# A two-layer local-attention kernel: input loaded ahead of the weights, 64 keys in the first tile of layer two, three weight remainders made by GpSimd, all orders rewritten

## The chip, the cores and the metric

One Trainium2 chip, all 8 cores, one program. The time is the device time in microseconds of the slowest core. Each core works on half a sequence (4 sequences, two cores each) and no core speaks to another.

## What is computed

The reference takes x of 4 x 1024 x 128 and is, cut to what matters:

```
n   = layernorm(x)
a   = attention in blocks of 32 tokens, 16 heads of 8, rotary, causal, projected by Wout   (of n)
y   = n
for layer in 0, 1:
    h = shift_token(y); q, k, v = split(h @ wqkv[layer])          # 8 heads of 64
    q, k = l2norm, rotary_xpos
    y = y + local_attention(q, k, v; windows of 64, each with the window before) @ wo[layer]
    h = layernorm(shift_token(y)); u, g = split(h @ w1 + b1); y = y + (u * gelu(g)) @ w2 + b2
out = x + sigmoid(y) * a * y
```

The last line as the kernel computes it: the attention result is halved, multiplied by the stream, and by tanh(y/2) + 1.

## The kernel before

Features lie on the partitions. A core holds 640 tokens in 5 tiles of 128 (some lie ahead of its own half, since each layer looks 66 tokens back); ten steps `i` = 0 to 9 are the 5 tiles of layer one and the 5 of layer two. Input is loaded and normalised in chunks of 128, 256 and 256 tokens (`ICHUNKS`).

Each engine runs a list of steps in a fixed order, written out as text (`PE_STEPS`, `ACT_STEPS`, `DVE_STEPS`, `POOL_STEPS`); a step is `name:number`. Engines meet through semaphores only, so a step that waits holds all behind it on its engine. SP's queue issues the loads, in the order of its code, and later the copies of V between partition halves. The eight PSUM banks are given out by tables (`B_Q`, `B_K` and so on); a step that takes a bank waits for its last readers.

The start: VectorE's `constants` fills a matrix of 1/128, loads bring an identity, and VectorE makes the centring matrix; until there is work TensorE runs `warm` matmuls of no use to the result. For each chunk: `n_centre` (TensorE), `n_square` (ScalarE), `n_variance` (TensorE), `n_logarithm`, `n_inverse` (ScalarE), `n_scale` (VectorE), and `n_shift` (ScalarE), which copies the chunk to `R[0]` with the upper 64 features one token later.

The projections of the layers run in three passes of a 1-pass fp32 form: the input is split into a high and a low part (`input_high`, `input_low`, VectorE, L1056 and L1061) and each third of the weights as well (`wqkv_high`, ScalarE, L829; `wqkv_low`, VectorE, L1005). `project` multiplies high by high, high by low and low by high, each of 512 columns.

```
mm(out_, l_hi, r_hi, True, False)
mm(out_, l_hi, r_lo, False, False)
return mm(out_, l_lo, r_hi, False, True)
```

In the first tile of a layer only a few queries are needed: `q_project:0` and `q_project:5` take 64 and 32 tokens, plain fp32 from the unsplit weights, with groups of heads stacked on the partitions. Keys are made for all 128 tokens.

A tile then goes: `q_square`, `k_square` (ScalarE), `q_sum`, `k_sum` (VectorE), `q_multiply`, `k_multiply` (VectorE, two passes each: cosine and sine tables, L1072 to L1074, L1093 to L1095), `q_add`, `k_add` (GpSimd, L1263, L1275), `norm_floor`, `norm_log`, `norm_inverse` (ScalarE), `q_scale`, `k_scale` (GpSimd, L1269, L1280), `q_turn`, `k_turn` (TensorE transposes, L506), `q_copy`, `k_copy` (ScalarE), `scores`, `maxima` and `subtract` (VectorE, L1102, L1112), `p_turn`, `exps`, `values`, `normalise`, `o_turn`, `o_copy`, `output`, `x_add`, and then the feed-forward part by chunks (`f_...`). The block attention (`a_project`, `a_multiply`, `a_rotate`, `a_expand`, `a_scores` ...) runs between these. GpSimd also scales the rotary tables of a layer (`tables`, L1236, L1239).

Of the kernel before, what the change touches and what calls it, by code (L numbers as in the profile page):

```python
# [101 lines left out]
B_S = (7, 0, 2, 0, 3, 5, 7, 6, 5, 1, 6, 4, 5, 1, 7, 1, 0, 2, 3, 1)
B_PT = (1, 5, 2, 0, 2, 4, 0, 2, 7, 2, 0, 7, 0, 1, 0, 5, 7, 2, 3, 5)
B_O = (1, 0, 3, 2, 3, 7, 0, 5, 6, 5)
B_OT = (1, 0, 7, 2, 4, 0, 4, 5, 3, 7)
B_Y = (2, 6, 1, 0, 4, 3, 4, 4, 1, 7)

B_FSTAT = (0, 2, 5, 4, 1, 7)
B_FUP = (7, 2, 1, 6, 3, 0, 7, 6, 3, 7, 1, 7, 3, 2, 6, 0, 7, 3)
B_FY = (0, 0, 3, 6, 6, 0)  # L110
# [3 lines left out]
    warm:0 warm:1 warm:2 warm:3 n_centre:0 warm:4 n_variance:0 warm:5 warm:6 warm:7 warm:8 warm:9 warm:10 warm:11  # L114
    warm:12 warm:13 warm:14 warm:15 warm:16 warm:17 warm:18 k_project:0 q_project:0 n_centre:1 n_centre:2
    n_variance:1 n_variance:2 a_project:0 a_project:1 a_project:2 a_values:0 a_project:3 a_project:4 a_project:5
    a_project:6 a_project:7 q_project:1 k_project:1 k_project:2 q_project:2 q_project:3 a_project:8 k_project:3
    q_turn:0 v_project:0 v_project:1 k_turn:0 a_project:9 a_project:10 q_turn:1 v_project:2 k_project:4 k_turn:1
    scores:0 a_project:11 v_project:3 a_values:1 q_project:4 p_turn:0 scores:1 p_turn:1 q_turn:2 q_turn:3 k_turn:2
    values:0 v_project:4 k_turn:3 scores:2 o_turn:0 scores:3 p_turn:2 k_turn:4 p_turn:3 output:0 values:1 q_turn:4  # L120
    p_turn:4 p_turn:5 o_turn:1 scores:4 a_scores:0 values:2 output:1 p_turn:6 p_turn:7 o_turn:2 f_centre:0
    a_turn:0 values:3 f_variance:0 a_output:0 output:2 o_turn:3 a_scores:1 f_ups:0 f_ups:1 f_ups:2 output:3
    a_scores:2 p_turn:8 a_out_turn:0 p_turn:9 f_down:0 f_centre:1 values:4 q_project:5 f_variance:1 k_project:5
    q_project:6 a_turn:1 k_project:6 o_turn:4 f_ups:3 f_ups:4 output:4 f_ups:5 q_turn:5 f_centre:2 a_values:2
    a_values:3 f_down:1 f_variance:2 k_turn:5 a_output:1 v_project:5 v_project:6 scores:5 q_project:7 k_turn:6
    k_project:7 q_turn:6 f_ups:6 f_ups:7 f_ups:8 a_out_turn:1 scores:6 p_turn:10 k_project:8 f_down:2 a_turn:2
    q_project:8 p_turn:11 a_out_project:0 v_project:7 p_turn:12 p_turn:13 values:5 k_project:9 v_project:8
    values:6 q_turn:7 k_turn:7 q_project:9 v_project:9 scores:7 o_turn:5 a_output:2 q_turn:8 k_turn:8 o_turn:6
    output:5 scores:8 output:6 a_values:4 q_turn:9 k_turn:9 p_turn:14 p_turn:15 p_turn:16 scores:9 f_centre:3
    values:7 p_turn:17 f_variance:3 p_turn:18 o_turn:7 values:8 p_turn:19 output:7 values:9 f_ups:9 o_turn:8  # L130
    f_ups:10 f_ups:11 a_scores:3 output:8 o_turn:9 f_down:3 f_centre:4 output:9 a_scores:4 f_variance:4 f_centre:5
    a_turn:3 a_out_project:1 f_variance:5 a_turn:4 a_output:3 a_out_turn:2 f_ups:12 a_output:4 f_ups:13 f_ups:14
    f_ups:15 f_ups:16 f_ups:17 f_down:4 a_out_turn:3 a_out_project:2 f_down:5 a_out_turn:4 a_out_project:3
    a_out_project:4
"""
ACT_STEPS = """
    n_square:0 n_logarithm:0 n_inverse:0 n_shift:0 wqkv_high:0 wqkv_high:1 q_square:0 k_square:0 n_square:1
    n_square:2 wqkv_high:2 n_logarithm:1 n_inverse:1 n_logarithm:2 n_inverse:2 n_shift:1 n_shift:2 norm_floor:0
# [3 lines left out]
    q_square:4 exps:0 exps:1 q_copy:2 q_copy:3 k_copy:2 norm_floor:4 v_copy:3 norm_log:4 k_copy:3 norm_inverse:4
    o_copy:0 exps:2 k_copy:4 exps:3 v_copy:4 q_copy:4 exps:4 exps:5 o_copy:1 exps:6 exps:7 f_square:0 a_exps:0
    o_copy:2 f_logarithm:0 f_inverse:0 f_move:0 o_copy:3 f_gate:0 f_gate:1 f_gate:2 exps:8 exps:9 f_square:1
    q_square:5 f_logarithm:1 f_inverse:1 k_square:5 q_square:6 f_move:1 a_exps:1 k_square:6 norm_floor:5 o_copy:4
    norm_log:5 norm_inverse:5 norm_floor:6 f_gate:3 f_gate:4 f_gate:5 f_square:2 norm_log:6 k_copy:5 f_logarithm:2
    a_out_turned:0 q_copy:5 f_inverse:2 norm_inverse:6 v_copy:5 v_copy:6 f_move:2 q_square:7 k_copy:6 k_square:7
    q_copy:6 f_gate:6 norm_floor:7 f_gate:7 f_gate:8 a_out_turned:1 norm_log:7 a_exps:2 norm_inverse:7 q_square:8
    exps:10 exps:11 k_square:8 exps:12 exps:13 v_copy:7 k_square:9 v_copy:8 q_copy:7 norm_floor:8 norm_log:8
    k_copy:7 norm_inverse:8 q_square:9 v_copy:9 norm_floor:9 o_copy:5 q_copy:8 k_copy:8 norm_log:9 norm_inverse:9  # L150
    a_kept:0 o_copy:6 q_copy:9 k_copy:9 exps:14 exps:15 f_square:3 exps:16 exps:17 f_logarithm:3 o_copy:7
# [9 lines left out]
    q_multiply:1 k_sum:1 k_multiply:1 a_multiply:8 q_sum:2 q_multiply:2 k_sum:2 k_multiply:2 q_multiply:3 k_sum:3
    a_multiply:9 q_sum:3 maxima:0 maxima:1 subtract:0 subtract:1 a_multiply:10 a_multiply:11 k_multiply:3
    a_spread:1 k_sum:4 q_sum:4 q_multiply:4 k_multiply:4 normalise:0 maxima:2 subtract:2 maxima:3 subtract:3
    maxima:4 maxima:5 subtract:4 subtract:5 x_add:0 normalise:1 maxima:6 maxima:7 subtract:6 subtract:7 maxima:8
    a_maxima:0 maxima:9 normalise:2 a_subtract:0 x_add:1 subtract:8 subtract:9 wqkv_low:3 normalise:3 f_scale:0
    a_normalise:0 x_add:2 a_maxima:1 wqkv_low:4 a_subtract:1 wqkv_low:5 f_hidden:0 f_hidden:1 f_hidden:2 x_add:3
    a_maxima:2 a_subtract:2 f_add:0 input_high:3 input_low:3 normalise:4 q_multiply:5 f_scale:1 q_sum:5 k_sum:5
    q_sum:6 q_multiply:6 k_sum:6 k_multiply:5 x_add:4 f_hidden:3 f_hidden:4 f_hidden:5 a_spread:2 k_multiply:6
    f_add:1 input_high:4 a_spread:3 input_low:4 f_scale:2 maxima:10 maxima:11 subtract:10 subtract:11
# [1203 lines left out]
```

## Time and profile before

| | us |
|---|---|
| median of 3 runs | 140.41 (140.02 to 140.51) |
| profiled execution, its own time | 140.66 |
| span of its slowest core (core 3) | 138.9 |
| spans of the 8 cores | 134.9 to 138.9 |

The profiled execution is 1.76 us longer than its longest span (start and end of the program), and 0.25 us longer than the median. Spans and rows are of one execution; a row names its core where it isn't core 3.

### The profile page before, as it was taken

To read this page: it belongs to the slowest core of one execution; us is meant where nothing else is said; L and a number is where in the kernel's file an instruction comes from. 1 tells how busy PE (TensorE), PEld (TensorE's weight loads), DVE (VectorE), ACT (ScalarE), POOL (GpSimd) and SP (SyncE) were. 2 spreads that over 40 slices of the span, in tenths; PEclk is the share of its full clock that TensorE was granted. 3 is DMA by queue.
4 is the path that set the end of the run, shared out by engine and by line. 5 is a ranking of instruction groups with operands and counts; after the bars stand their busy time and mean duration, and the time that the engine had idled before them with its cause. 6 is when DMAs were issued, how large, how long until landed. Compare 5 with 4: busy or idle time off the path is not lost.

```text
span 138.9 us, 4574 instructions; the slowest of 8 cores (134.9 to 138.9 us)
## 1 busy us (share of the span) xinstructions
PE 126.8 (91%) x1690; PEld 103.5 (75%) x1690; DVE 110.8 (80%) x252; ACT 90.3 (65%) x206; POOL 59.2 (43%) x67
## 2 busy tenths in 40 slices
PE   5695699998999999999998989999999999989970
PEld 5593478766887989798686858778789888967760
DVE  1063996999999799699898989999999756674683
ACT  3161965999683535695499679868645487269950
POOL 2045455999989960022128363447990000000000
PEclk9999969999999999999999999999999999999998
DMA  3799994051021020000000040004300000000001
GB/s 42 256 269 315 296 287 185 2 117 38 5 58 26 20 62 0 5 0 5 2 0 5 0 111 11 0 0 107 92 5 0 5 0 5 0 5 0 7 24 57
DMA packets 5621, 8.41 MB, mean 61 GB/s; under 512 B 608, under 2 KB 3040, under 8 KB 5600
## 3 DMA queue, kind: packets, MB, share of 16 engines
q1 hardware_dynamic: 5600, 8.12, 21.0%
q8 instruction: 14, 0.23, 0.6%
q14 instruction: 7, 0.06, 0.1%
HBM read 5.71 MB, written 0.28 MB: 43 GB/s over the span
## 4 chain that ended last, share of the span: by engine, by line
PE 75%; DVE 8%; issue 5%; ACT 4%; POOL 3%; DMA 2%; SPq 0%; DVEq 0%; ACTq 0%; POOLq 0%
PE ps L497 59%; PE ps L506 16%; DMA x_in<-in_xT 2%; DVE lsplit L1061 1%; DVE R L1179 1%; POOL kr L1275 1%; ACT gel L947 1%; DVE nt L1084 1%; POOL qr L1263 1%; DVE kcos L1095 1%; DVE ksin L1093 1%; POOL kr L1280 1%; DVE hid L1170 1%; DVE A_OUT L1195 1%; DVE vexp L1032 1%
## 5 line engine op out<-in xcount | busy, mean ns | idle before, releaser
L497 PE MATMUL ps<-wqkv,lsplit 128*128 128x512 f32 x84 | 25.2, 425 | 2.5 <-issue 1.7
L497 PEld LDWEIGHTS ps<-wqkv,lsplit 128*128 128x128 f32 x84 | 14.7, 192 | 6.5 <-issue 2.9
L1263 POOL TENSOR_TENSOR qr<-qcos,qsin 128x512 f32<-128x512 f32 (+2 forms) x10 | 11.4, 1144 | 13.4 <-DVE qcos L1074 13.4
L908 ACT ACTIVATE pT<-ps 128x512 f32<-128x512 f32 (+2 forms) x20 | 10.2, 546 | 8.7 <-PE ps L506 6.4
L1275 POOL TENSOR_TENSOR kr<-kcos,ksin 128x512 f32<-128x512 f32 x10 | 13.2, 1320 | 5.9 <-DVE kcos L1095 5.9
L497 PE MATMUL ps<-fh,w 128*128 128x256 f32 (+7 forms) x72 | 13.3, 328 | 0.1
L786 ACT ACT_TABLE_LOAD x10 | 12.8, 1283 | 0.9 <-PEq L1365 0.7
L1102 DVE TENSOR_REDUCE smax<-ps 128x4 f32<-128x512 f32 (+2 forms) x20 | 11.8, 615 | 0.7 <-PE ps L497 0.7
L1112 DVE TENSOR_TENSOR prob<-ps,smax 128x512 f32<-128x512 f32 (+2 forms) x20 | 11.8, 618 | 0.3
L497 PEld LDWEIGHTS ps<-fh,w 128*128 128x128 f32 (+1 forms) x72 | 10.3, 178 | 1.4 <-issue 0.5
L1269 POOL TENSOR_TENSOR qr<-qr,rnorm 128x512 f32<-128x512 f32 (+2 forms) x10 | 9.6, 957 | 3.3 <-ACT rnorm L876 3.3
L497 PE MATMUL ps<-oT,wo 128*128 128x128 f32 (+2 forms) x80 | 11.0, 280 | 0.0
L1280 POOL TENSOR_TENSOR kr<-kr,rnorm 128x512 f32<-128x512 f32 x10 | 10.4, 1045 | 1.0 <-ACT rnorm L876 0.8
L853 ACT ACTIVATE sq<-ps 128x512 f32<-128x512 f32 (+2 forms) x10 | 5.4, 541 | 8.1 <-PE ps L497 8.1
L497 PEld LDWEIGHTS ps<-oT,wo 128*128 128x128 f32 x80 | 9.9, 191 | 0.8 <-issue 0.4
L506 PE MATMUL ps<-const,prob 128*128 128x128 f32 x70 | 10.5, 278 | 0.0
L497 PE MATMUL ps<-V,pT 128*64 128x65 f32 (+1 forms) x160 | 10.3, 225 | 0.0
L497 PE MATMUL ps<-kT,qT 64*64 64x128 f32 (+1 forms) x288 | 9.4, 269 | 0.0
L497 PEld LDWEIGHTS ps<-VB,pT 128*64 128x64 f32 x128 | 8.1, 137 | 1.7 <-issue 1.6
L1254 POOL TENSOR_TENSOR kexp<-kR,const 128x512 f32<-128x512 f32 (+1 forms) x5 | 4.5, 911 | 10.8 <-PE ps L497 10.8
L497 PEld LDWEIGHTS ps<-V,pT 128*64 128x64 f32 (+1 forms) x160 | 8.9, 134 | 0.3 <-issue 0.3
L497 PE MATMUL ps<-VB,pT 128*64 128x65 f32 x128 | 9.1, 224 | 0.0
(117 smaller groups left out, 312.3 us busy)
## 6 DMA issues: line engine op xcount, KB each, us to landing
VB<-V SPq DMA_DIRECT2D x16, 130.0 KB, 2.3
...
```

Source lines behind the costliest of these rows:

```text
L497: return nc.tensor.matmul(out_, l, r, start=start, stop=stop, skip_group_check=True)
L506: return nc.tensor.matmul(out_, in_, unit, is_transpose=True, start=True, stop=True, skip_group_check=True)
L786: act.add_instruction(mybir.InstLoadActFuncSet(name=nc.get_next_instruction_name(), engine=mybir.EngineType.Activation, act_func_set_id=wh ...
L853: nc.scalar.activation(sq[:, 0, 0:q_width(i)], ps[:, B_Q[i], 0:q_width(i)], ACT.Square).then_inc(l_qsq, 1)
L908: nc.scalar.activation(pT[:, grp, 0:q_chunks(i) * P], ps[:, B_PT[n], 0:q_chunks(i) * P], ACT.Exp).then_inc(l_exp[grp], 1)
L1102: v.tensor_reduce(smax[:, i % 2, PAIRS * grp:PAIRS * grp + nc_], ps[:, B_S[2 * i + grp], 0:nc_ * P].rearrange("p (s k) -> p s k", s=nc_), ...
L1112: v.tensor_tensor(prob[:, i % 2, grp, 0:nc_ * P].rearrange("p (s k) -> p s k", s=nc_), ps[:, B_S[2 * i + grp], 0:nc_ * P].rearrange("p (s ...
L1254: g.tensor_tensor(kexp[:, t % 2, 0:n * P].rearrange("p (b h k) -> p b h k", b=n, h=INGRP), tile(kR, t)[:, P - w:P].rearrange("p (b k) -> p ...
L1263: g.tensor_tensor(qr[:, i % 2, 0:q_width(i)], qcos[:, 0:q_width(i)], qsin[:, 0:q_width(i)], ALU.add).then_inc(l_qadd, 1)
L1269: g.tensor_tensor(q, q, rnorm[:, i % 2, q_norms(i)].unsqueeze(2).broadcast_to([P, q_heads(i), HD]), ALU.mult).then_inc(l_qn, 1)
L1275: g.tensor_tensor(kr[:, i % 2, :], kcos[:], ksin[:], ALU.add).then_inc(l_kadd, 1)
L1280: g.tensor_tensor(hd(kr[:, i % 2, :]), hd(kr[:, i % 2, :]), rnorm[:, i % 2, HEADS:2 * HEADS].unsqueeze(2).broadcast_to([P, HEADS, HD]), AL ...
```

## The change

- Loads: all three chunks of x go ahead of the weights; the first is issued by ScalarE instead of SP. The key tables have one more place (64 columns) for the new narrow tile.
- The split of the first input chunk reads X directly, as two operations of 64 partitions each for the high and for the low part, instead of waiting for `n_shift:0`.
- `constants` is cut in two (`constants`, `centre`), behind `zeros`.
- Layer two's first tile (i = 5) has 64 keys: `k_project:5` is two plain fp32 matmuls of 256 columns from the unsplit weights, and the steps after it (`k_square`, `k_sum`, `k_multiply`, `k_add`, `k_scale`, `k_turn`, `k_copy`) are half as wide.
- The three low parts of layer two's weights are made by GpSimd (`wqkv_rest:3` to `:5`) instead of VectorE (`wqkv_low:3` to `:5`).
- All orders and bank tables are new; there are 20 `warm` steps instead of 19, one of them amid the first layer and two near the end.

```diff
 ACT_STEPS = """
-    n_square:0 n_logarithm:0 n_inverse:0 n_shift:0 wqkv_high:0 wqkv_high:1 q_square:0 k_square:0 n_square:1
-    n_square:2 wqkv_high:2 n_logarithm:1 n_inverse:1 n_logarithm:2 n_inverse:2 n_shift:1 n_shift:2 norm_floor:0
+    n_square:0 n_square:1 n_logarithm:0 n_inverse:0 wqkv_high:0 n_shift:0 n_logarithm:1 n_square:2 n_inverse:1
+    wqkv_high:1 q_square:0 n_shift:1 n_logarithm:2 k_square:0 n_inverse:2 norm_floor:0 wqkv_high:2 q_square:1
+    k_square:1 norm_log:0 norm_inverse:0 n_shift:2 norm_floor:1 q_copy:0 norm_log:1 q_square:2 v_copy:0 masks:0
+    norm_inverse:1 k_square:2 v_copy:1 v_copy:2 k_copy:0 q_square:3 norm_floor:2 norm_log:2 k_square:3 exps:0
...
 DVE_STEPS = """
-    constants:0 zeros:0 n_scale:0 input_high:0 input_low:0 wqkv_low:0 wqkv_low:1 q_multiply:0 k_sum:0 k_multiply:0
-    wqkv_low:2 q_sum:0 n_scale:1 a_spread:0 n_scale:2 a_multiply:0 a_multiply:1 a_multiply:2 input_high:1
-    a_multiply:3 input_low:1 a_multiply:4 input_high:2 a_multiply:5 input_low:2 a_multiply:6 a_multiply:7 q_sum:1
+    zeros:0 constants:0 centre:0 n_scale:0 wqkv_low:0 input_high:0 input_low:0 n_scale:1 wqkv_low:1 input_high:1
+    q_sum:0 input_low:1 k_sum:0 n_scale:2 q_multiply:0 wqkv_low:2 q_sum:1 q_multiply:1 a_spread:0 input_high:2
+    a_multiply:0 a_multiply:1 k_sum:1 a_multiply:2 a_multiply:3 k_multiply:0 input_low:2 a_multiply:4 a_multiply:5
+    a_multiply:6 a_multiply:7 k_multiply:1 q_multiply:2 q_sum:2 k_multiply:2 maxima:0 k_sum:2 maxima:1 subtract:0
...
 POOL_STEPS = """
+    k_add:4 a_rotate:3 k_scale:4 q_add:4 q_scale:4 wqkv_rest:3 a_expand:0 a_rotate:4 a_rotate:5 wqkv_rest:4
+    wqkv_rest:5 tables:2 tables:3 a_expand:1 a_expand:2 a_expand:3 a_expand:4 q_add:5 k_add:5 q_add:6 k_add:6
...
         def table_width(L, which):
-            return (TILES + (L == 1 and which == 0)) * HD
+            return (TILES + (L == 1)) * HD
...
             sp.dma_start(const[:], a["const"]).then_inc(const_in, 16)
-            load_x(0)
+            for c in range(1, NCH):
+                load_x(c)
             load_wqkv(0)
             load_wqkv(1)
             sp.dma_start(vecs[:], a["vecs"]).then_inc(vecs_in, 16)
             load_ltab(0)
             load_ltab(1)
-            for c in range(1, NCH):
-                load_x(c)
             load_wqkv(2)
...
-                project(i, 1, B_K[i], l_k)
+                if i == TILES:
+                    L, w = i // TILES, k_width(i)
+                    pe.wait_ge(wqkv_loaded[3 * L + 1], 16)
+                    pe.wait_ge(f_x, NCH * (L - 1) + 1)
+                    for r in range(P // k_rows(i)):
+                        last = mm(ps[64 * r:64 * r + 64, B_K[i], 0:w], R[2 * L][:, P - k_rows(i):P],
+                                  wqkv_in[:, INNER + w * r:INNER + w * r + w])
+                    last.then_inc(l_k, 1)
...
+            nc.scalar.dma_start(cols(x_in, ICHUNKS[0]), cols(a["xT"], ICHUNKS[0])).then_inc(x_loaded[0], 16)
             load_set(EXP_AND_LN)
...
+                if n == 0:
+                    dve.wait_ge(zeros_made, 1)
+                    dve.wait_ge(n_x, 1)
+                    last = [v.tensor_copy(hi, x) for hi, x in moved(lsplit[0][:, 0])][-1]
+                    last.then_inc(l_hi, 1)
+                    return
...
+            def wqkv_rest(n):
+                L, part = n // 3, n % 3
+                pool.wait_ge(wqkv_hi, n + 1)
+                g.tensor_tensor(third(wqkv[:, L, 1], part), third(wqkv_in, part), third(wqkv[:, L, 0], part).bitcast(F32),
+                                ALU.subtract).then_inc(wqkv_made, 1)
```

## Rows read from the trace of the kernel before

**Rows 1.** The page: busy time of each engine; shares of the chain that ended last.

```profile
PE 126.8 (91%) x1690; PEld 103.5 (75%) x1690; DVE 110.8 (80%) x252; ACT 90.3 (65%) x206; POOL 59.2 (43%) x67
...
PE 75%; DVE 8%; issue 5%; ACT 4%; POOL 3%; DMA 2%; SPq 0%; DVEq 0%; ACTq 0%; POOLq 0%
```

**Rows 2.** Spans and mean granted clock of four cores.

```profile
core 1: 136.4 us, clock 0.994
...
core 3: 138.9 us, clock 0.983
...
core 5: 136.1 us, clock 0.983
core 6: 134.9 us, clock 0.977
```

**Rows 3.** Timelines, first block-attention projection of cores 3, 1, 5, 6 (start, length).

```profile
16.66 0.83 PE L497 MATMUL ps<-X,awt 128*128 128x32 f32 x6 [0.69 <-DVE kcos L1095]
...
15.77 0.83 PE L497 MATMUL ps<-X,awt 128*128 128x32 f32 x6 [0.69 <-DVE kcos L1095]
...
15.50 0.83 PE L497 MATMUL ps<-X,awt 128*128 128x32 f32 x6 [0.69 <-DVE kcos L1095]
...
14.11 0.83 PE L497 MATMUL ps<-X,awt 128*128 128x32 f32 x6 [0.57 <-DVE kcos L1095]
```

**Rows 4.** Windows (busy PE, PEld, DVE, ACT, POOL; clock): core 1, core 5, core 3 twice.

```profile
26.00:30.00 4.00, 3.64 (x23) 2.38 (x25) 4.00 (x8) 3.65 (x9) 4.00 (x5) 1.00 0.44 102
...
26.00:30.00 4.00, 3.84 (x24) 3.03 (x26) 4.00 (x8) 3.55 (x9) 4.00 (x5) 0.81 0.45 102
...
18.00:22.00 4.00, 4.00 (x12) 3.16 (x12) 3.56 (x14) 2.07 (x6) 1.72 (x4) 0.57 0.92 297
22.00:26.00 4.00, 4.00 (x19) 3.05 (x18) 3.08 (x7) 3.58 (x10) 2.91 (x4) 1.00 0.20 74
```

**Rows 5.** Timeline of core 3, first 15 us.

```profile
5.47 0.28 ACT L794 ACTIVATE sq<-ps 128x128 f32<-128x128 f32 x1 [3.45 <-PE ps L497]
...
7.44 0.29 DVE L991 TENSOR_TENSOR X<-sq,ps 128x128 f32<-128x128 f32 x1 [4.29 <-ACT sq L805]
...
9.95 1.84 DVE L1005 TENSOR_TENSOR wqkv<-wqkv_in,wqkv 128x512 fp32r<-128x512 f32 x2
...
13.97 0.42 DVE L1072 TENSOR_TENSOR qsin<-ps,lrot 128x256 f32<-128x256 f32 x1 [2.19 <-ACT sq L853]
```

**Rows 6.** Issue to landing: x of core 3, x of core 6, first weights of core 3.

```profile
DMA to landing us min/median/max: 3.4/6.9/7.2
...
DMA to landing us min/median/max: 2.2/7.0/7.1
...
DMA to landing us min/median/max: 3.7/4.8/7.4
```

**Rows 7.** Groups by line and shape, core 3 (busy us, mean ns).

```profile
L1275 POOL TENSOR_TENSOR kr<-kcos,ksin 128x512 f32<-128x512 f32 x10 | 13.2, 1320 | 5.9 <-DVE kcos L1095 5.9
...
L1084 DVE TENSOR_REDUCE nt<-sq 128x8 f32<-128x512 f32 x10 | 6.8, 676 | 0.0
```

**Rows 8.** Chain in order of time (a turn of four, a projection); timeline, `q_project:0`.

```profile
82.42 0.44 PE ps L506 x4
82.86 0.70 PE ps L497 x3
...
12.76 0.65 PE L497 MATMUL ps<-wqkv_in,R 128*64 128x256 f32 x4
```

**Rows 9.** Timeline of core 3: `a_scores:1`, and TensorE's wait at `q_project:7`.

```profile
58.16 0.27 PE L497 MATMUL ps<-amask,ident_bf 32*32 32x128 bf16 x16
...
81.48 0.94 PE L497 MATMUL ps<-wqkv,lsplit 128*128 128x512 f32 x3 [0.63 <-DVE lsplit L1061]
```

**Rows 10.** Timeline of core 3: GpSimd behind `q_scale:4`, first instruction and `a_expand:2`, six later.

```profile
45.43 0.86 POOL L1236 TENSOR_TENSOR ltab<-ltab,vecs 128x384 f32<-128x384 f32 x1
...
50.87 1.04 POOL L1254 TENSOR_TENSOR kexp<-kR,const 128x512 f32<-128x512 f32 x1 [0.96 <-PE ps L497]
```

More of the change, by code:

```diff
@@ L102 @@
[L102 to L110, printed above, removed]
-PE_STEPS = """
[L114 to L134, printed above, removed]
@@ L142 @@
[L142 to L146, printed above, removed]
@@ L147 @@
[L147 to L151, printed above, removed]
@@ L160 @@
-    a_multiply:3 input_low:1 a_multiply:4 input_high:2 a_multiply:5 input_low:2 a_multiply:6 a_multiply:7 q_sum:1
[L161 to L169, printed above, removed]
@@ L170 @@
-    a_normalise:1 q_multiply:7 k_sum:7 q_sum:7 k_multiply:7 f_hidden:6 f_hidden:7 f_hidden:8 maxima:12 maxima:13
-    f_add:2 input_high:5 subtract:12 subtract:13 input_low:5 k_multiply:8 normalise:5 q_sum:8 k_sum:8 q_multiply:8
-    normalise:6 k_sum:9 k_multiply:9 q_sum:9 q_multiply:9 maxima:14 maxima:15 a_normalise:2 x_add:5 subtract:14
-    subtract:15 maxima:16 subtract:16 maxima:17 a_spread:4 subtract:17 x_add:6 maxima:18 subtract:18 normalise:7
-    maxima:19 subtract:19 f_scale:3 normalise:8 normalise:9 f_hidden:9 x_add:7 f_hidden:10 f_hidden:11 x_add:8
@@ new lines @@
+    a_multiply:0 a_multiply:1 k_sum:1 a_multiply:2 a_multiply:3 k_multiply:0 input_low:2 a_multiply:4 a_multiply:5
+    a_multiply:6 a_multiply:7 k_multiply:1 q_multiply:2 q_sum:2 k_multiply:2 maxima:0 k_sum:2 maxima:1 subtract:0
+    subtract:1 q_sum:3 k_sum:3 k_multiply:3 normalise:0 a_multiply:8 q_multiply:3 q_sum:4 k_multiply:4 k_sum:4
+    a_spread:1 x_add:0 q_multiply:4 maxima:2 maxima:3 subtract:2 a_multiply:9 subtract:3 a_multiply:10 maxima:4
+    a_multiply:11 subtract:4 maxima:5 maxima:6 normalise:1 subtract:5 subtract:6 maxima:7 subtract:7 maxima:8
@@ new lines @@
+    x_add:1 subtract:8 normalise:2 maxima:9 subtract:9 normalise:3 f_scale:0 x_add:2 a_maxima:0 a_maxima:1
+    a_subtract:0 a_subtract:1 f_hidden:0 f_hidden:1 f_hidden:2 a_maxima:2 x_add:3 a_subtract:2 f_add:0
+    input_high:3 input_low:3 normalise:4 q_sum:5 f_scale:1 q_multiply:5 q_sum:6 k_sum:5 q_multiply:6 k_multiply:5
+    k_sum:6 f_hidden:3 f_hidden:4 f_hidden:5 k_multiply:6 x_add:4 f_add:1 a_spread:2 input_high:4 input_low:4
+    a_normalise:0 a_normalise:1 a_spread:3 f_scale:2 k_multiply:7 k_sum:7 q_multiply:7 f_hidden:6 f_hidden:7
@@ new lines @@
+    f_hidden:8 q_sum:7 k_sum:8 k_multiply:8 f_add:2 input_high:5 maxima:10 input_low:5 maxima:11 q_sum:8
+    subtract:10 a_normalise:2 subtract:11 maxima:12 maxima:13 subtract:12 q_multiply:8 subtract:13 normalise:5
+    k_multiply:9 q_multiply:9 q_sum:9 k_sum:9 x_add:5 normalise:6 maxima:14 maxima:15 subtract:14 maxima:16
+    subtract:15 subtract:16 maxima:17 subtract:17 x_add:6 maxima:18 subtract:18 normalise:7 a_spread:4 maxima:19
+    subtract:19 normalise:8 f_scale:3 normalise:9 a_maxima:3 a_subtract:3 f_hidden:9 x_add:7 x_add:8 x_add:9
@@ L182 @@
-    k_add:3 k_scale:3 q_add:4 k_add:4 k_scale:4 a_expand:0 a_expand:1 q_scale:4 tables:2 a_rotate:4 a_rotate:5
-    tables:3 a_expand:2 a_expand:3 a_expand:4 q_add:5 q_add:6 q_scale:5 k_add:5 k_scale:5 k_add:6 k_scale:6
-    q_scale:6 q_add:7 k_add:7 q_scale:7 k_add:8 k_scale:7 q_add:8 q_scale:8 k_scale:8 k_add:9 q_add:9 k_scale:9
-    q_scale:9
+    value_ones:0 sum_ones:0 tables:0 tables:1 q_add:0 q_scale:0 a_rotate:0 a_rotate:1 q_add:1 k_add:0 a_rotate:2
+    k_scale:0 k_add:1 q_add:2 k_scale:1 k_add:2 q_scale:1 k_scale:2 q_scale:2 k_add:3 q_add:3 k_scale:3 q_scale:3
@@ L642, in k_turn @@
                 take(B_KT[i], (l_kT, i + 1))
-                for c in range(PAIRS):
+                for c in range(k_width(i) // P):
                     last = turn(ps[:, B_KT[i], c * P:(c + 1) * P], kr[:, i % 2, c * P:(c + 1) * P])
@@ L985, in zeros @@
                 v.memset(R[0][64:P, 0:1], 0.0)
+                for part in range(2):
+                    v.memset(lsplit[0][64:P, part, 0:1].bitcast(F32), 0.0)
                 v.memset(R[1][64:P, WIN:WIN + 1], 0.0).then_inc(zeros_made, 1)
```

141 lines of the change are left out of this document (101 added, 40 removed).

## The prediction

> **What bounds the kernel now.** I read the page first: TensorE is busy 91% of the span, VectorE 80%, and the chain that ended last is 75% TensorE [rows 1]. That looks like a kernel bound by TensorE from end to end. The comparison of cores says something else. All eight run the same program, and they reach the first block-attention projection at different times, because their first input lands at different times. From that step to the end of the span core 1 takes 136.4 - 15.77 = 120.6 us, core 5 120.6, core 6 120.8, and core 3, the slowest, 122.2 [rows 2, 3]. So a lead at the start reaches the end one for one: this is the row on which the whole forecast stands. And core 5 had its TensorE at a granted clock of 0.81 in a stretch where core 1 had 1.00, with TensorE shown as busy for nearly the whole of it, and lost nothing [rows 2 to 4]. There TensorE isn't the bound: VectorE is busy 4.00 of 4 us and GpSimd too [rows 4]. The Trainium skill, Perfetto Trace Analysis, section Identifying the Most-Contended Engine, says that matmul busy time is no good measure of how near TensorE is to its limit; these windows agree (full at either clock, same end).
>
> Core 3 has 1.6 us more than core 1 after that step (122.2 - 120.6). Its clock fell to half, 1.2 GHz, behind a stretch with gaps on TensorE (mean 0.57 in the window from 18 us), and VectorE then stood idle 0.44 + 0.92 = 1.36 us in eight [rows 4]. That is what the half clock cost.
>
> **The start, step by step (core 3).** Now: x lands, ScalarE squares it at 5.47, `n_scale:0` is at 7.44, the two weight remainders take 1.84 us from 9.95, and VectorE begins `q_multiply:0` at 13.97 [rows 5]; from there it hardly rests. The two later chunks of x take some 7 us to land, since they are queued behind 1.4 MB of weights and tables [rows 6].
>
> After: the first chunk is issued at 0.7 by ScalarE and the second takes its place in SP's queue. The second chunk has twice the bytes; its bounds are the first chunk's landing now, 1.2 + 3.4 = 4.6, and that of the first weights, 1.6 + 3.7 = 5.3 [rows 6]. I take 4.6, as only little moves ahead of it. `n_square:1` now stands ahead of `n_logarithm:0` on ScalarE, so this landing gates all: centring and square add about 1.3 us (5.9), and the rest of the norm as now (7.44 - 5.47 = 1.97 from the square's start, 1.1 from the variance [rows 5]) puts `n_scale:0` at 7.0. The first weights land about 6.5 (0.5 us later issue, 256 KB more ahead of them), and `wqkv_high:0` ends at 7.5, `n_shift:0` at 8.2, the second chunk's inverse at 9.4, `wqkv_high:1` at 10.0. VectorE: `wqkv_low:0` to 8.3, the split of the first chunk, now four small operations, to 9.2, `n_scale:1` to 9.9, `wqkv_low:1` to 11.3 (it meets GpSimd's `tables`, as the pair of 1.84 us does now [rows 5]; 0.68 is what VectorE needs for 512 columns otherwise [rows 7]). Then `input_high:1`, `q_sum:0`, `input_low:1` to 12.5, `k_sum:0`, `n_scale:2`, and `q_multiply:0` at 13.9.
>
> So VectorE is at `q_multiply:0` no sooner than now (13.97), but with six steps done that now come after it: two scalings, the two operations of an input split, two sums, 2.7 us together (0.68 the large sum, the five others of half its width 0.4 each). **Term 1: -2.8 us.** Its bounds: -3.5 if the second chunk comes 0.7 sooner than I say, -1.5 if it and the weights come 1.3 later (4.8 instead of 3.7 us for the weights [rows 6]).
>
> **What may give part of it back.** With the new order `maxima:0` comes at 26.4 on VectorE, by adding the steps from 13.9 on. It waits for `scores:0`, and that for `k_copy:0`, which stands on ScalarE behind `masks` and two `v_copy`: about 26, and half a microsecond more for the scores. **Term 2: +0.5** (0 to +1.5).
>
> **The half clock.** TensorE has gaps after as well (7.0 to 8.2, 10.6 to 11.3, 14.7 to 15.4 by the same walk), so some core will likely fall again, but `warm` steps lie between. Bounds 0 and -1.36 [rows 4]; both are as near. **Term 3: -0.7.**
>
> **64 keys.** `k_project:5` was a projection of 0.70 us; now four passes of 256 columns, as `q_project:0` has (0.65 with filling and emptying, about 0.43 in a stream). `k_turn:5` loses two of four transposes, 0.22 us [rows 8]. One `warm` amid the layer costs 0.22. So TensorE's sum falls by 0.27 to 0.3: **term 4: -0.3** (0 to -0.5). On VectorE, two multiplies and a sum fall from 0.68 to 0.4 each, 0.8 us, and the step no longer waits for an input split.
>
> **Weights to GpSimd.** VectorE loses three subtractions, 2 us or more, most of it where TensorE had work and nothing waited. With the shorter key steps this can take away waits such as the 0.63 us at `q_project:7`, where TensorE stood for `input_low:4` [rows 9]. **Term 5: -0.5** (0 to -1.0). On GpSimd the three come behind `q_scale:4`, ahead of `tables:2` and of `a_expand:1`. Nearest row for one: 1.32 us [rows 7]; bounds 0.92 (VectorE now, half of the pair [rows 5]) and twice that, 1.84: 2.8 to 5.5 in all, I take 4.0. GpSimd would end `a_expand:1` 5.5 + 0.2 + 0.4 + 4.0 = 10.1 us behind `q_scale:4`: 5.5 is what lies from 45.43 to the end of one `a_expand` without its 0.96 of waiting [rows 10], 0.2 the wider table, 0.4 `a_expand:0`. Without any lead of GpSimd's that is at 55.5; `a_scores:1` needs it at 58.2 now [rows 9] and at about 54.4 with the lead. GpSimd must thus be 1.1 us ahead at `q_scale:4`. By the same walk `k_scale:0` comes six microseconds earlier than now and GpSimd is fed by VectorE's multiplies, so it gets about VectorE's lead, over 2. Hidden: 0. The Trainium skill, GPSIMD Engine Reference, section 4.1 Engine selection, gives elementwise work to VectorE, with GpSimd about two times slower for two inputs; the row agrees (1.32 against 0.92). By that rule the move makes three operations of 2.8 us into 5.5, which counts only in the rival below.
>
> **Nothing for the rest:** the load issued by ScalarE stands ahead of a table load, and ScalarE then waits 3.45 us for its first square [rows 5]; 64 KB more of tables delay what is loaded behind them 0.25 us, and awt and the rotary tables are needed over a microsecond after they would land; the two `warm` near the end fill a wait for ScalarE. The order of some 600 other steps is new too; I can't cost that from rows, and put 0 with 1 us either way.
>
> **Sum:** -2.8 + 0.5 - 0.7 - 0.3 - 0.5 = -3.8, so 140.66 - 3.8 = 136.9 for an execution like the profiled one; the median of the runs shown is 0.25 lower: **136.6 us**. The likeliest case's own range, with each term's distance to its bounds and the 1 us of the orders added as independent (root of squares: 1.6 down, 2.1 up), is 135.0 to 138.7.
>
> **Rivals.**
> - *GpSimd takes the place* (the skill's rule above). If it gets no lead at `q_scale:4`, the gain can't exceed 58.2 - 55.5 = 2.7 us with the operations at 1.32; at 1.84 each it is 1.2. For it: GpSimd is full 4.00 of 4 in the stage [rows 4]. Against: its start is early. Time: 137.7 to 139.2. Chance 0.12.
> - *The new orders give the lead back.* From 50 us on TensorE is the bound and its waits for others are few, 0.63 us the longest of that stage [rows 9]. The list after is new everywhere, and five or six such stalls more, in layer two's start where ScalarE, VectorE and TensorE hand on in turn, eat 3.5 us. Nothing in the profile speaks for it but that the stage is tight. Time: 140.1 (139.8 to 140.9). Chance 0.13.
> - *Slower: the half clock lasts longer.* Place: from the first gaps at 7 us until TensorE has long been full. Price: half a microsecond of TensorE's work for each at half clock. Without term 3 the sum is -3.1, and now's loss of 1.36 falls away; a half clock of T us gives 0.5 T - 4.5. No gain is left at T = 9, and at 10.3 it decides for slower by over 0.5%; at T = 12 the time is 141.9. For it: core 3 fell in such a stretch; fewer `warm` steps stand ahead of 12 us. Against: now's falls end within 4 us, and the first stage is VectorE's. Chance 0.09.
> - The forecast: 0.66.
>
> **Chances.** Under 0.5% (0.7 us) is no change that a measurement of this kernel can tell. Faster 0.66 + 0.12 = 0.78; same 0.13; slower 0.09. The range leaves out the slower case, half of the case of no gain and little below the forecast's own lower end, which I take 0.8 further down since the terms of the start can fall together: 134.2 to 140.2.
>
> **What would show it.** Right: `n_scale:0` near 7.0 and `q_multiply:0` near 13.9 with both sums and both scalings ahead of it; the first full-tile projection soon after 12.5; VectorE full from 14 on with at most half a microsecond at `maxima:0`; `k_project:5` of four passes; a distance of about 120 us or less from VectorE's equal state to the end. Wrong: the second chunk of x landing after 5.5 us; GpSimd full and `a_scores:1` waiting for `a_expand:1`; a granted clock at half for over 5 us; TensorE's waits after 50 us over 4 us in sum.

## The result, and the profile after

| | before | after |
|---|---|---|
| median | 140.22 us (139.75 to 140.51, 4 runs) | 134.42 us (134.27 to 134.91, 4 runs) |
| profiled execution | 140.66 | 134.27 |
| spans of its cores | 134.9 to 138.9 | 131.7 to 132.5 |

The ratio is 0.9596 [0.9556, 0.9636]: 4.0% faster, 5.8 us by the medians. The forecast was 3.8 us less (136.6); the time is in its range (134.2 to 140.2) near the lower end, and below the likeliest case's own range (135.0 to 138.7). The direction held; the gain was undersized by two microseconds, and two terms (2 and 4) were wrong in kind.

The page of after (slowest core, 4), to be read against [rows 1]: busy times, and the chain that ended last. TensorE is busy 3.8 us less, but the shares say as little as before about where the gain came from; a DMA has come into the chain.

```profile
PE 123.0 (93%) x1691; PEld 101.0 (76%) x1691; DVE 107.4 (81%) x253; ACT 88.6 (67%) x206; POOL 60.7 (46%) x70
...
PE 75%; DMA 7%; DVE 5%; ACT 5%; issue 4%; SPq 3%; ACTq 0%; DVEq 0%
```

Spans and clocks of the cores of [rows 2]:

```profile
core 1: 131.8 us, clock 1.000
...
core 3: 132.2 us, clock 1.000
...
core 5: 132.0 us, clock 1.000
core 6: 131.7 us, clock 0.998
```

The cores now end within 0.8 us of each other, where they were 4 us apart. The measured time is that of the slowest core, so this alone is a gain: averaged over the executions compared, the mean of the eight spans fell 4.2 us (136.35 in 32 executions of before, 132.12 in 4 of after), and the slowest core's distance from that mean fell from 1.6 to 0.6. Now and then an execution is in a slower state, with a lower granted clock on one die; such executions are left out of the medians of the experiments and of all means.

Timeline of core 3 after, the start (start, length), beside [rows 5]: the two squares, the first `n_scale`, `wqkv_low:1`, `q_multiply:0`, and `maxima:0`.

```profile
4.25 0.28 ACT L815 ACTIVATE sq<-ps 128x128 f32<-128x128 f32 x1 [1.78 <-PE ps L509]
5.53 0.39 ACT L815 ACTIVATE sq<-ps 128x256 f32<-128x256 f32 x1 [1.00 <-PE ps L509]
...
6.76 0.29 DVE L1021 TENSOR_TENSOR X<-sq,ps 128x128 f32<-128x128 f32 x1 [3.66 <-ACT sq L826]
...
9.82 0.69 DVE L1035 TENSOR_TENSOR wqkv<-wqkv_in,wqkv 128x512 fp32r<-128x512 f32 x1
...
13.41 0.42 DVE L1117 TENSOR_TENSOR qsin<-ps,lrot 128x256 f32<-128x256 f32 x1
...
25.71 0.42 DVE L1148 TENSOR_REDUCE smax<-ps 128x2 f32<-128x256 f32 x1
```

`q_multiply:0` is 0.56 us sooner than in [rows 5] and stands behind 2.7 us of steps that came after it there: 3.3 us gained on this core, which was the latest of the eight in before. Over the eight cores `q_multiply:0` comes at 13.2 on average in both kernels, so the mean gain there is the 2.7 us of steps. `maxima:0` has no bracket, so it waited for nothing worth showing.

Windows of core 3 after (busy PE, PEld, DVE, ACT, POOL; clock), beside [rows 4]: clock 1.00 instead of 0.57, VectorE 4.00 and 3.90 instead of 3.56 and 3.08.

```profile
18.00:22.00 4.00, 3.95 (x18) 2.91 (x17) 4.00 (x12) 3.90 (x12) 3.72 (x5) 1.00 0.99 306
22.00:26.00 4.00, 3.44 (x35) 2.32 (x34) 3.90 (x8) 2.57 (x5) 4.00 (x4) 1.00 0.65 177
```

Timeline of core 3 after, GpSimd behind `q_scale:4` (`wqkv_rest:3`, `a_expand:1` and `2`, `a_expand:3`), and TensorE's `a_scores:1`, beside [rows 9, 10]:

```profile
40.92 1.27 POOL L1290 TENSOR_TENSOR wqkv<-wqkv_in,wqkv 128x512 fp32r<-128x512 f32 x1
...
49.62 2.06 POOL L1306 TENSOR_TENSOR kexp<-kR,const 128x512 f32<-128x512 f32 x2
54.91 1.04 POOL L1306 TENSOR_TENSOR kexp<-kR,const 128x512 f32<-128x512 f32 x1 [3.22 <-PE ps L509]
...
53.97 0.28 PE L509 MATMUL ps<-amask,ident_bf 32*32 32x128 bf16 x16
```

GpSimd is 4.5 us ahead of its old place (40.92 against 45.43), is done with both expansions 2.3 us before `a_scores:1`, and then waits 3.22 us for TensorE. The cover of the moved weights is real.

TensorE's waits on core 3, from 45 us to the end: 0.8 us in sum, where before had 2.0, its longest for the attention's subtraction (0.7) and an input split (0.6, [rows 9]).

```profile
PE ps L509 <- DVE prob L1158: 0.4, 1, 0.4
PE ps L518 <- DVE hid L1216: 0.2, 1, 0.2
PE ps L509 <- DVE kcos L1141: 0.2, 1, 0.2
```

### The profile page after: what moved, and what is told of

Its sections match the earlier page's. It is cut to its first block, busy times and chain, and to the rows that moved or that the text cites. A ratio compares the mean times of both kernels' runs of the same rounds, so it can differ in the third digit from the quotient of the medians.

```text
span 132.5 us, 4583 instructions; the slowest of 8 cores (131.7 to 132.5 us)
## 1 busy us (share of the span) xinstructions
PE 123.0 (93%) x1691; PEld 101.0 (76%) x1691; DVE 107.4 (81%) x253; ACT 88.6 (67%) x206; POOL 60.7 (46%) x70
## 4 chain that ended last, share of the span: by engine, by line
PE 75%; DMA 7%; DVE 5%; ACT 5%; issue 4%; SPq 3%; ACTq 0%; DVEq 0%
PE ps L509 57%; PE ps L518 17%; DMA wqkv_in<-in_wqkv 7%; ACT lmask L840 1%; ACT sq L879 1%; ACT V L904 1%; DVE wqkv L1035 1%; SPq L448 1%; SPq L452 1%; SPq L445 1%; DVE smax L1148 1%; DVE A_OUT L1241 1%; DVE kcos L1141 1%; DVE prob L1158 1%; ACT wqkv L850 0%
## 5 line engine op out<-in xcount | busy, mean ns | idle before, releaser
L509 PE MATMUL ps<-wqkv,lsplit 128*128 128x512 f32 x81 | 23.7, 418 | 0.4 <-DVE wqkv L1035 0.4
L509 PEld LDWEIGHTS ps<-wqkv,lsplit 128*128 128x128 f32 x81 | 13.9, 189 | 4.1 <-issue 0.9
L1327 POOL TENSOR_TENSOR kr<-kcos,ksin 128x512 f32<-128x512 f32 (+1 forms) x10 | 12.4, 1242 | 5.8 <-DVE kcos L1141 5.8
L1333 POOL TENSOR_TENSOR kr<-kr,rnorm 128x512 f32<-128x512 f32 (+1 forms) x10 | 9.9, 999 | 6.3 <-ACT rnorm L897 6.2
L938 ACT ACTIVATE oT<-ps 128x512 f32<-128x512 f32 (+2 forms) x10 | 5.4, 544 | 6.0 <-PE ps L518 6.0
L509 PE MATMUL ps<-mean_w 128*128 128x128 f32 x40 | 7.5, 330 | 1.8 <-DVE mean_w L1004 1.3
```

The lines of the kernel that those rows point to most:

```text
L509: return nc.tensor.matmul(out_, l, r, start=start, stop=stop, skip_group_check=True)
L938: nc.scalar.activation(oT[:, 0:q_width(i)], ps[:, B_OT[i], 0:q_width(i)], ACT.Copy).then_inc(l_oT, 1)
L1327: g.tensor_tensor(kr[:, i % 2, 0:k_width(i)], kcos[:, 0:k_width(i)], ksin[:, 0:k_width(i)], ALU.add).then_inc(l_kadd, 1)
L1333: g.tensor_tensor(k, k, rnorm[:, i % 2, k_norms(i)].unsqueeze(2).broadcast_to([P, k_heads(i), HD]), ALU.mult).then_inc(l_kn, 1)
```

## The experiments

Medians below stand beside 134.42 of after; the kernel before took 139.69 to 140.05 in each of these comparisons. "Mean span" is that of the eight cores over the executions compared (after 132.12, before 136.35), which can tell smaller differences than the slowest core can.

**The loads back, the orders kept.**

```
-            for c in range(1, NCH):
-                load_x(c)
+            load_x(0)
...
+            for c in range(1, NCH):
+                load_x(c)
```

> The changed kernel with the loads in the old order: the first chunk of x is issued by SyncE, the second and third behind the first two thirds of the weights and the tables, as before; all orders of steps stay new. The second chunk then lands about 7 us after its issue, at about 11.5 us instead of before 4.4, and the square of it, which now stands ahead of the first chunk's logarithm, holds the whole start up by 6.4 us (n_square:1 at 11.6 instead of 5.2, n_scale:0 at 12.6 instead of 6.2). Theory (a lead or a lag at the start reaches the end one for one): 134.4 + 6.4 = 140.8 us, 140 to 141.5, a ratio to the kernel before of 1.00 to 1.01. Rival (the gain comes mostly from the later orders and slack behind the start takes up a lag): under 137.5 us, a ratio under 0.98.

141.66 us, ratio 1.0126 [1.0049, 1.0204]: 7.2 us lost, 0.2 over the upper end of the theory's range. Core 4 (slowest), the second square and `n_scale:0`; in after they were at 5.17 and 6.20 on that core:

```profile
12.97 0.38 ACT L816 ACTIVATE sq<-ps 128x256 f32<-128x256 f32 x1 [7.03 <-PE ps L510]
...
14.20 0.29 DVE L1021 TENSOR_TENSOR X<-sq,ps 128x128 f32<-128x128 f32 x1 [11.16 <-ACT sq L827]
```

The norm is 8.0 us late and the core ends 7.5 late (140.0 against 132.5). Over the eight cores `n_scale:0` is 6.9 us late on average and the mean span 6.9 longer; in all sixteen cores of the two profiled executions 125.0 to 126.3 us lie between `n_scale:0` and the end, wherever it stands between 6.2 and 14.2. The lag at the start reaches the end; the slack behind it takes up almost nothing.

**The loads alone, in the kernel before.**

```
+            nc.scalar.dma_start(cols(x_in, ICHUNKS[0]), ...)
...
+            for c in range(1, NCH):
+                load_x(c)
             load_wqkv(0)
```

> The kernel before with the new order of the loads alone (the first chunk of x issued by ScalarE, the others ahead of the weights), old orders of steps. Theory (the loads only allow the gain; the orders of the start, which put both chunks' norm first, take it): the norm of the first chunk starts up to 1 us earlier, but the first weights land 0.5 us later, and the steps behind are listed for the late second chunk: 139.0 to 140.7 us, a ratio of 0.99 to 1.003. Rival (the early landing is the gain itself): near the 3.6 us of the start, 136.5 to 137.5 us, a ratio of 0.975 to 0.98.

138.89 us, ratio 0.9933 [0.989, 0.9976]; mean span 135.35, 1.0 less than before. Core 3, `n_scale:0` and `q_multiply:0`:

```profile
5.97 0.29 DVE L991 TENSOR_TENSOR X<-sq,ps 128x128 f32<-128x128 f32 x1 [2.73 <-ACT sq L804]
...
11.67 0.42 DVE L1072 TENSOR_TENSOR qsin<-ps,lrot 128x256 f32<-128x256 f32 x1 [2.48 <-POOL lrot L1239]
```

`q_multiply:0` is 2.3 us sooner than in [rows 5], but core 3 was the latest there: over the eight cores of the two profiled executions it is 1.3 us sooner, and their mean span is 1.3 shorter too. So the loads are worth about one microsecond by themselves, passed on in full; with old loads the new orders lost time (the run above), so loads and orders need each other.

**More filling in before** (eleven more `warm` steps in TensorE's gaps of the start).

```
-    warm:18 k_project:0 q_project:0 n_centre:1 n_centre:2
+    warm:18 warm:19 ... warm:23 k_project:0 q_project:0 n_centre:1 n_centre:2
+    warm:24 warm:25 n_variance:1 n_variance:2 warm:26 ... warm:29
```

> The kernel before with eleven more of the small multiplications that compute nothing (warm) in TensorE's gaps of the start. Theory (TensorE's fall to half clock on single cores cost the slowest core up to 1.4 us): no core shows a granted clock under 0.97 over its span, and the slowest core's span comes to 137.0 to 138.0 instead of 138.9, the ratio 0.985 to 0.995. Rival (the clock follows the core's late input, not the cause of its lateness): clocks rise, the time stays, 0.998 to 1.002. Second rival: the warm steps themselves stand in the way of the first projections: slower, up to 1.01.

139.51 us, ratio 0.9976 [0.9935, 1.0017]: no change that can be told. The theory's clocks and profiled span held, its ratio did not; that is nearer the first rival's. The clock stays up, core 3 in the window of [rows 4]:

```profile
18.00:22.00 4.00, 4.00 (x28) 3.33 (x28) 3.93 (x16) 2.94 (x8) 2.35 (x4) 1.00 0.99 322
```

The profiled slowest core came down from 138.9 to 137.6, but the mean span is the same (136.44). In the executions of before in this comparison, the quarter of the cores whose mean clock was under 0.988 ended at 137.9 and the others at 135.8; here no core is under 0.99. So the added steps seem to cost the cores that had never fallen about what they give back to those that had. The clock's share of the result is not fixed by this: 1.3 us between the two profiled executions, 0.5 for the slowest core over the executions compared, and the interval of the ratio includes no change.

**Less filling in after** (`warm:8` to `16` left out).

```
-    warm:7 q_project:0 n_variance:2 warm:8 warm:9 warm:10 warm:11 k_project:0 warm:12 warm:13 warm:14 warm:15
-    warm:16 q_project:1 ...
+    warm:7 q_project:0 n_variance:2 k_project:0
+    q_project:1 ...
```

> The changed kernel without nine of its warm steps (8 to 16, between the third chunk's variance and the second query projection, about 8 to 13 us). Theory (the warm steps are what keeps TensorE at the full clock through the new start): at least one core falls to half clock between 8 and 24 us, and the slowest core's time rises by 0.5 to 2 us, to a ratio of 0.963 to 0.975 against 0.960. Rival (VectorE bounds the stretch, and the new order has gaps short enough): same time as the changed kernel, within 0.3 us, whatever the clock.

134.60 us, ratio 0.9608 [0.9489, 0.9728]. Windows of TensorE (busy, clock), core 0 and core 7:

```profile
12.00:15.00 3.00, 3.00 (x8) 0.50 0.95 304
...
12.00:15.00 3.00, 2.93 (x19) 1.00 1.02 320
```

Four of eight cores fell to half clock; core 0 did 8 instructions in a window where the four that hadn't fallen did 17 to 20, and the whole window counts as busy. That the steps keep the clock up is shown. The time differs by 0.2 us, inside the interval, so the theory's 0.5 to 2 us for the slowest core is not shown. What a fall costs a core can be read from the executions: the 12 cores with a mean clock under 0.988 ended at 132.7, the 20 others of the same executions at 132.0; in the profiled one they had not started later (`n_scale:0` at 6.8 on average, 6.7 on the others).

**128 keys again.**

```
-            return P // 2 if i == TILES else P
+            return P
```

> The changed kernel with 128 keys again in the second layer's first tile (one full key projection, four transposes, full multiplies and sum), all orders as changed. Theory (TensorE bounds layer two): TensorE's sum grows by 0.27 and VectorE's by 0.8 us at a place where it has a little slack, so +0.3 to +0.6 us against the changed kernel, a ratio of 0.962 to 0.964. Rival (the shorter key steps on VectorE are what shortened layer two): +0.8 us or more, a ratio over 0.965. Second rival: no difference, within 0.2 us.

135.26 us, ratio 0.9683 [0.9621, 0.9745]; mean span 132.74, 0.6 more. By the time (+0.8) and the ratio this is the rival's result. Core 0: on TensorE `q_project:6` and `k_project:5`, `6`, the three `f_ups`, and the `output:4` behind them, on VectorE `k_sum:5` and the second pass of `q_multiply:6`; first this kernel:

```profile
62.81 2.34 PE L509 MATMUL ps<-wqkv,lsplit 128*128 128x512 f32 x9
...
65.42 0.69 DVE L1129 TENSOR_REDUCE nt<-sq 128x8 f32<-128x512 f32 x1 [0.29 <-ACT sq L879]
65.42 3.09 PE L509 MATMUL ps<-fh,w 128*128 128x256 f32 x12
...
66.62 0.68 DVE L1119 TENSOR_TENSOR qcos<-ps,ltab 128x512 f32<-128x512 f32 x1
...
67.42 0.66 PEld L509 LDWEIGHTS ps<-fh,w 128*85 128x85 f32 x4 [0.51 <-issue]
...
69.21 1.13 PE L509 MATMUL ps<-oT,wo 128*128 128x128 f32 x8
```

and after:

```profile
63.79 0.65 PE L509 MATMUL ps<-wqkv_in,R 128*64 128x256 f32 x4
...
65.29 0.42 DVE L1129 TENSOR_REDUCE nt<-sq 128x4 f32<-128x256 f32 x1
...
65.61 2.76 PE L509 MATMUL ps<-fh,w 128*128 128x256 f32 x12
...
68.82 1.13 PE L509 MATMUL ps<-oT,wo 128*128 128x128 f32 x8
```

With 128 keys TensorE reaches `f_ups` sooner (65.42 against 65.61; 2.97 us behind the start of `q_project:5` against 3.07), and then needs 3.79 us to `output:4` instead of 3.21. The last `f_ups` uses the bank of `q_project:6`, so it must wait for `q_multiply:6`, which is queued on VectorE behind `k_sum:5` (0.69 us, 0.42 with 64 keys). `q_multiply:6` ends at 67.30, and the weights of the last `f_ups` (85 columns) are loaded at 67.42 behind a gap of 0.51 us; after shows no such gap. The narrow projection saves TensorE nothing; it pays through VectorE. That this bank is what holds it is read from the code and these times; the profile puts the gap to no engine. From `q_project:5` to the end the eight cores take 70.3 us on average here and 69.8 in after, so this stage holds 0.5 of the 0.6.

**The low halves back on VectorE.**

```
-... q_scale:4 wqkv_rest:3 a_expand:0 a_rotate:4 a_rotate:5 wqkv_rest:4 wqkv_rest:5 tables:2 ...
+... subtract:9 wqkv_low:3 normalise:3 ... a_maxima:1 wqkv_low:4 a_subtract:0 a_subtract:1 wqkv_low:5 ...
```

> The changed kernel with the low halves of the second layer's weights made by VectorE again, at three places near where the kernel before had them. Theory (TensorE is the bound there; VectorE has room, so the move to GpSimd is worth little): VectorE has 2 to 3 us more, the time is 0 to 0.5 us longer, a ratio of 0.960 to 0.964. Rival (VectorE's share of this stretch is what made the distance from there to the end 2.6 us shorter than before): +1 us or more, a ratio over 0.967.

134.66 us, ratio 0.9665 [0.9601, 0.9729]; mean span 132.54, 0.4 more, as the theory had it. Core 3, two of the three subtractions on VectorE:

```profile
51.08 0.68 DVE L1035 TENSOR_TENSOR wqkv<-wqkv_in,wqkv 128x512 fp32r<-128x512 f32 x1
...
55.86 0.80 DVE L1035 TENSOR_TENSOR wqkv<-wqkv_in,wqkv 128x512 fp32r<-128x512 f32 x1
```

The first fills a wait for TensorE; the other two delay what follows. 0.68 here against 1.27 on GpSimd: the slower engine is the better place because it had nothing due. The Trainium skill, GPSIMD Engine Reference, section 4.1 Engine selection, puts GpSimd at about twice VectorE's time for two inputs; the rows agree (1.9), and the kernel is faster against that preference.

**More work on VectorE and on TensorE**, early and late: four multiplications that nothing reads, or five `warm` steps.

```
+            def idle(_):
+                for c in range(4):
+                    v.tensor_tensor(tile(spare, c), centre_w[:], mean_w[:], ALU.mult)
...
-    a_multiply:6 a_multiply:7 k_multiply:1
+    a_multiply:6 a_multiply:7 idle:0 k_multiply:1
```

> The changed kernel with four more VectorE multiplications of 128x128 that nothing reads, ahead of k_multiply:1 (about 22 us). They take about 0.29 us each, 1.2 us in all. Theory (VectorE is the bound from 13 to 24 us, where every core has it busy 2.00 us of 2): the time grows by nearly the whole, +0.9 to +1.2 us, a ratio of 0.966 to 0.969. Rival (TensorE is the bound there too, as its busy share says): +0.3 us or less.

136.56 us, ratio 0.9755 [0.9715, 0.9796]: +2.1; mean span +1.7. Core 3:

```profile
21.56 2.20 DVE L1248 TENSOR_TENSOR spare<-centre_w,mean_w 128x128 f32<-128x128 f32 x4
...
26.30 0.30 PE L510 MATMUL ps<-lmask,ident_bf 64*64 64x256 bf16 x4 [1.43 <-DVE qcos L1120]
```

The four took 2.20 us, not 1.2, and TensorE's `scores:0` stood 1.43 us for VectorE. The time is over the theory's range, because the work was longer than I had reckoned; in kind the theory held, 0.8 us of mean span for each microsecond added.

```
-    v_project:3 warm:17 k_turn:0
+    v_project:3 warm:17 warm:20 warm:21 warm:22 warm:23 warm:24 k_turn:0
```

> The changed kernel with five more warm steps on TensorE (0.22 us each, 1.1 us in all) behind warm:17 (about 23 us). Theory (VectorE is the bound there, TensorE has room): +0.3 us or less. Rival (TensorE bounds from there on): +1.1 us, a ratio of 0.967 to 0.968.

135.49 us, ratio 0.9683 [0.9641, 0.9725]: +1.1, the rival's number and not the theory's. Core 3: `scores:0` a microsecond later than after's 24.92, and `maxima:0` behind it:

```profile
25.95 0.30 PE L509 MATMUL ps<-lmask,ident_bf 64*64 64x256 bf16 x4 [0.30 <-ACT kT L926]
...
26.73 0.42 DVE L1148 TENSOR_REDUCE smax<-ps 128x2 f32<-128x256 f32 x1 [1.21 <-PE ps L509]
```

So my picture of VectorE as the only bound there falls. In the stretch where VectorE is full and TensorE shows gaps, time added to either goes to the end: each reaches `maxima:0` with nothing to spare.

```
-... normalise:9 a_maxima:3 a_subtract:3 f_hidden:9 ...
+... normalise:9 idle:0 a_maxima:3 a_subtract:3 f_hidden:9 ...
```

> The changed kernel with the same four VectorE multiplications (1.2 us) behind normalise:9, at about 110 us. Theory (TensorE bounds from about 50 us): +0.4 us or less. Rival (VectorE paces the end as well): +0.9 us or more.

135.58 us, ratio 0.9686 [0.964, 0.9732]: +1.2, mean span +0.8; theory fell here too. Core 4:

```profile
110.08 0.21 DVE L1177 RECIPROCAL rinv<-ps 128x8 f32<-128x8 f32 x1 [1.32 <-PE ps L510]
...
110.93 0.88 DVE L1248 TENSOR_TENSOR spare<-centre_w,mean_w 128x128 f32<-128x128 f32 x4
...
113.58 1.32 PE L510 MATMUL ps<-fh,w 128*128 128x160 f32 x8 [0.78 <-DVE hid L1217]
```

VectorE had idled 1.32 us just before, and TensorE still waits 0.78: the idle time lies ahead of a result that VectorE needs, the work was put behind it, ahead of one that TensorE needs.

```
-... a_turn:1 f_down:1 ...
+... a_turn:1 warm:20 warm:21 warm:22 warm:23 warm:24 f_down:1 ...
```

> The changed kernel with five more warm steps on TensorE (1.1 us) ahead of f_down:1, at about 72 us. Theory (TensorE bounds from about 50 us on): +0.9 to +1.1 us, a ratio of 0.966 to 0.968. Rival (the end is paced by the hand-overs between VectorE, ScalarE and TensorE, TensorE having room): +0.4 us or less.

135.56 us, ratio 0.9679 [0.9638, 0.9719]: +1.1, as expected.

**A candidate: the last third of the weights earlier.**

```
+            load_wqkv(2)
             load_ltab(0)
             load_ltab(1)
-            load_wqkv(2)
...
-    n_inverse:2 norm_floor:0 wqkv_high:2 q_square:1
+    n_inverse:2 wqkv_high:2 norm_floor:0 q_square:1
```

> The changed kernel with the last third of the first layer's weights loaded ahead of the two rotary tables, and its high half ahead of norm_floor on ScalarE. In the changed kernel this third lands at 13.5 us, and the chain from it goes through ScalarE and VectorE to the value projection at 15.2 us; VectorE stands idle about 1 us in all between 10 and 16 us. Theory (VectorE bounds this stretch): the idle time of 0.3 to 0.4 us behind the weights goes, and the time falls by 0.3 to 0.4 us, a ratio of 0.957. Rival (the tables, which then land later, hold up GpSimd's table step and the first multiplies by up to 1 us): +0.3 to +1 us.

134.40 us, ratio 0.9636 [0.9588, 0.9683], mean span 132.18: no difference, a miss for both. The idle time that I meant to remove was core 4's; core 3 of after has `wqkv_low:2` 0.38 us behind `qcos`'s start at 13.74, with no wait. No tried version beats the changed kernel.

**Layer two in the old order, behind the new start.** Orders and banks of before from the second layer's first projection on; keys and weights as changed.

```
-... f_variance:1 q_project:5 q_project:6 k_project:5 ...
+... f_variance:1 q_project:5 k_project:5 q_project:6 a_turn:1 k_project:6 o_turn:4 a_output:0 f_ups:3 ...
```

> The changed kernel with the orders of before, and their banks, from the second layer's first query projection on (about 62 us), on all engines; keys and weights stay as changed. Three steps of the block attention that before has done by then (a_output:0, a_out_turn:0, a_normalise:0) stand among the first steps of that stage, and the two late warm steps are left out. Theory (the order of the second layer is worth what the start, the keys and the weights leave unexplained): +1.2 to +1.8 us against the changed kernel, a ratio of 0.968 to 0.974. Rival (the second layer gains by the keys and the weights alone, its order is worth nothing): +0.4 us or less, a ratio under 0.964.

142.84 us, ratio 1.0196 [1.0159, 1.0233]: far outside both. TensorE on core 6 at the seam:

```profile
62.90 0.65 PE L492 MATMUL ps<-wqkv_in,R 128*64 128x256 f32 x4 [0.49 <-DVE on L1161]
...
65.92 0.63 PE L501 MATMUL ps<-const,pA 128*128 128x128 f32 x4 [1.43 <-ACT pTA L840]
...
73.40 0.24 PE L501 MATMUL ps<-const,oA 32*128 32x32 f32 x1 [1.66 <-DVE oA L1058]
```

The graft made waits of its own, 3.6 us on a projection and two steps of the block attention (the last is one of the three that I had to place by hand), and two cores fell in clock (0.967 and 0.969) and ended at 141.2 and 140.1. Core 6 kept 0.991: 5.3 us longer than after, 1.7 without the three waits. That would fit the theory, but it is a subtraction and not a measurement. No run shows by itself what layer two's order is worth.

## Why the prediction was right in direction, and short in size

By its terms, on core 3, which went from 138.9 to 132.2, 6.7 us (terms 4 and 5 are means over the eight cores):

| term | forecast | found | by |
|---|---|---|---|
| 1 the start | -2.8 | -3.3 (mean of the cores -2.7) | timeline of the start |
| 2 wait at `maxima:0` | +0.5 | 0 | no wait in its row |
| 3 half clock | -0.7 | up to -1.36 | windows: clock 1.00 |
| 4 64 keys | -0.3 | -0.6 | mean span, keys undone |
| 5 weights on GpSimd | -0.5 | -0.4 | mean span, undone |
| the other orders | 0 | -1.0 to -2.4 | what is left of 6.7 with term 3 in full or at nothing |

The rows also divide the gain by place. `q_project:5`, layer two's first projection, on core 3 of before and of after:

```profile
66.47 0.43 PE L497 MATMUL ps<-wqkv_in,R 128*32 128x128 f32 x8
```

```profile
62.37 0.42 PE L509 MATMUL ps<-wqkv_in,R 128*32 128x128 f32 x8
```

So 4.1 of core 3's 6.7 us are gained ahead of it and 2.6 behind; over the eight cores it is 2.7 and 2.1. Behind it the keys give 0.5 and the weights nothing (69.7 us to the end with them on VectorE, 69.8 in after), so about 1.5 us there go with the new order and banks of layer two, which the prediction put at nothing. Ahead of it, terms 1, 3 and 5 as found come to 5.1 on core 3 and the rows have 4.1: either term 3 is smaller or the new orders lost something there. The division is rough, since the two kernels have not done quite the same steps by then.

- *A lead at the start reaches the end one for one.* Right, and the row it stood on was the right one: a mean lag of 6.9 us came out as 6.9, a mean lead of 1.3 as 1.3. It goes further than I said. I took the stage around 26 to 30 us as VectorE's and that from 50 us on as TensorE's; added work passed through on both engines, early and late, at 0.8 to 1.0 us of mean span for each microsecond that the trace shows added.
- *Term 1* was mis-sized by 0.5 on core 3 and by 0.1 on the mean. `n_scale:0` came at 6.76 (7.0 said). `wqkv_low:1` ended at 10.51 and not at 11.3: it took 0.69 where the walk left it 1.3 (from `wqkv_high:1` at 10.0), more than the 0.92 of its own row, and GpSimd's first table step came only at 10.40, as it ended. Of the 0.8 us, 0.4 went in a wait for `n_shift:1` ahead of `input_high:1`, so that `q_multiply:0` was 0.5 sooner than said.
- *Term 2* failed as a step. VectorE arrives at `maxima:0` at 25.7 (26.4 said), and the scores are just ready: `scores:0` began at 24.92, not at 26, and ended at 25.66. I had put 26 for `k_copy:0` by the length of ScalarE's queue; it came at 23.96.
- *Term 3*: I put half of the loss as recovered because gaps stayed. They stayed, and no core fell; with nine `warm` steps fewer, four did. The sign is right; the size for the whole kernel stays open, up to 1.3 by the profiled executions, and perhaps nothing by the ratio's interval.
- *Term 4* was right in sign by the wrong mechanism. TensorE's projection got no shorter; VectorE's sum and multiplies did, and TensorE waits for them through a bank. I had named those 0.8 us on VectorE and given them no price there.
- *Term 5* and its cover held: GpSimd's steps 1.27 (I said 1.32), `a_scores:1` at 53.97 (54.4), and there GpSimd waits for TensorE and not the reverse. One comparison of the prediction was loose: 1.32 against 0.92 is 1.4 times, not two; against VectorE's 0.68 to 0.80 without that interference GpSimd's 1.27 is 1.6 to 1.9 times.
- *The other orders*, put at 0 with 1 either way, are the term that was mis-sized most: they hold 1.0 to 2.4 us on core 3, and layer two's about 1.5 on the mean, which no run isolated. TensorE's waits behind 45 us fell from 2.0 to 0.8, which is less than that; whether they are the cause was not shown.
- *The rivals.* GpSimd didn't take the place. No lead was given back over the whole. The half clock didn't come at all, so the slower case had no start. The misses of terms 1, 2 and 3 and of the orders all go one way, and the time is in the range by 0.2 us, by the 0.8 that its lower end was put below the likeliest case's: that was luck as much as reckoning.
- What I left out is that the time is a maximum over eight cores. A start that depends on the load's landing on each core, and a clock that falls on some, cost the mean less than the slowest: 1.0 of the 5.2 us (mean over the executions) by which the slowest span fell is the spread.
